# Cross attention of a decoder layer: probability transposes placed between the rounds of the next tile's scores

**Profiler page.** One profiled execution on the slowest core, in us unless ns is written; L12 is line 12 of the kernel. 1 busy time (PEld: TensorE's weight loads), 2 busy tenths in 40 slices (PEclk: granted clock), 3 DMA queues, 4 the chain that ended last, 5 costly groups with the idle time before them and its releaser, 6 DMA issues. The chain is left out here.

```text
span 911.1 us, 17898 instructions
## 1 busy us (share of the span) xinstructions
PE 788.7 (87%) x7084; PEld 593.2 (65%) x7084; DVE 571.1 (63%) x1068; ACT 265.7 (29%) x484; POOL 331.4 (36%) x420
## 2 busy tenths in 40 slices
PE   6889899898989968987899898568776999999995
PEld 3679786645444347964555556346545999999995
DVE  6546889998998964646767764487784421122225
ACT  3900000000000014523434444234444334444441
POOL 7214656665665734830112112245554000000002
PEclk9856989999999998979999999687895999999998
DMA  3000000000000057043778850000000000000001
GB/s 74 1 1 1 1 1 1 0 1 1 0 0 1 0 122 157 23 111 91 165 192 191 165 136 2 1 1 1 1 0 1 2 24 24 25 23 23 23 0 40
DMA packets 26613, 37.08 MB, mean 41 GB/s; under 512 B 12355, under 2 KB 21237, under 8 KB 26547
## 3 DMA queue, kind: packets, MB, share of 16 engines
q1 hardware_dynamic: 26547, 36.16, 17.0%
HBM read 34.32 MB, written 1.84 MB: 40 GB/s over the span
## 5 line engine op out<-in xcount | busy, mean ns | idle before, releaser
L407 POOL TENSOR_TENSOR early<-R 128x128 f32<-128x128 f32 (+6 forms) x112 | 169.0, 1509 | 121.4 <-DVE R L866 117.9
L1234 PE MATMUL ps<-early,head_win 128*128 128x64 f32 (+6 forms) x448 | 136.6, 433 | 13.9 <-DVE R L819 13.0
L1224 PE MATMUL ps<-R,blockones 128*128 128x8 f32 (+54 forms) x440 | 123.4, 407 | 17.8 <-DVE R L795 12.2
L1224 PEld LDWEIGHTS ps<-R,blockones 128*128 128x128 f32 x440 | 78.6, 215 | 59.3 <-DVE R L795 38.7
L1424 PE MATMUL ps<-w2r,R 128*112 128x128 f32 x1024 | 116.9, 273 | 0.0
L1424 PEld LDWEIGHTS ps<-w2r,R 128*112 128x112 f32 x1024 | 115.9, 177 | 1.4
L1234 PEld LDWEIGHTS ps<-early,head_win 128*128 128x128 f32 x448 | 80.9, 215 | 50.9 <-POOL early L407 18.7
L685 ACT ACTIVATE R<-ps,b1e 128x448 f32<-128x448 f32 x128 | 78.6, 635 | 110.7 <-PE ps L1411 110.7
L1115 DVE SCALAR_TENSOR_TENSOR v_nat<-ps,ew,v_nat 112x128 f32<-112x128 f32 x128 | 36.0, 344 | 113.8 <-PE ps L1424 104.1
L866 DVE TENSOR_TENSOR R<-R 128x16 f32<-128x16 f32 (+54 forms) x110 | 87.3, 794 | 4.0 <-DVE R L860 0.3
L860 DVE TENSOR_TENSOR R<-ps,R 128x16 f32<-128x16 f32 (+54 forms) x110 | 67.8, 616 | 24.1 <-PE ps L1224 23.9
(11 more groups left out here) (244 smaller groups left out, 1205.4 us busy)
## 6 DMA issues: line engine op xcount, KB each, us to landing
R<-in_ctx SPq DMA_DIRECT2D x16, 1344.0 KB
qtr<-qkeep SPq DMA_DIRECT2D x64, 56.0 KB, 3.9
R<-in_ctx SPq DMA_DIRECT2D x16, 156.0 KB
w1r<-in_L_ffn_W SPq DMA_DIRECT2D x8, 256.0 KB, 2.7
w2r<-in_L_ffn_W SPq DMA_DIRECT2D x8, 256.0 KB, 3.3
res<-in_x SPq DMA_DIRECT2D x1, 896.0 KB, 6.4
qkeep<-qx SPq DMA_DIRECT2D x8, 112.0 KB, 2.2
out<-v_nat SPq DMA_DIRECT2D x4, 224.0 KB, 2.5
```

Of the source, the lines that this page charges most:

```text
L407: nc.gpsimd.tensor_tensor(o, K[:, bs, 0:W], Q[:, bs, t:t + 1].broadcast_to([128, HB, W]), ALU.mult).then_inc(s_Tq, 1)
L1224: mm = pe.matmul(ps[:, 2 * half + c, 0:GB * t], blockones[:, :], Tw[:, half, c * GB * t:(c + 1) * GB * t], start=True, stop=True)
L1234: mm = pe.matmul(ps[:, 4 + 2 * half + c, 0:GB * W], head_win[:, (7 - t % T8) * H:(15 - t % T8) * H], Tq[:, half, t % 2, c * GB * W:(c + 1) ...
```

**Old kernel.**

| what | value |
|---|---|
| time, median of 3 runs | 910.83 us (909.68 to 916.69) |
| the profiled execution | 912.8 us, span 911.1 us |
| TensorE busy (whole span) | 788.7 us, 87% |
| VectorE / ScalarE / GpSimd busy | 571.1 / 265.7 / 331.4 us |
| stretch 480 to 500 us, inside the cross attention | TensorE 18.32, VectorE 14.01, ScalarE 8.62 us busy; granted clock 1.00 |
| products with the context (L1365) | 52.0 us busy, 48 groups of 16; 12.9 us idle before them, all ended by ScalarE's copy L627 |
| exponential (L658) | 24.7 us busy, mean 1542 ns, x16, then 192 ns each to read the accumulated sum |

**Task.**

```python
# x: (32, 56, 128), context: (32, 1500, 128)
x = layernorm(x + self_attention(x, ...))
q = x @ Wq.T + bq
k = context @ Wk.T + bk
v = context @ Wv.T + bv
w = softmax(q @ k.T / sqrt(128))       # (32, 56, 1500)
x = layernorm(x + w @ v)
x = layernorm(x + feed_forward_block(x, ...))   # attention + 8 experts, top 2
```

**Change tried.** The computation stays the same; only the order of instructions on three engines changes. On TensorE, the first and second group of probability transposes of tile i-1 move from behind the scores of tile i to between its rounds (behind rounds 0 and 1). On ScalarE, the copies of the turned probabilities are spread: the first goes ahead of the copy of the turned next-stage input, and the third goes ahead of the exponential of tile i, behind which it stood. On VectorE the second turn of tile i+1's context moves from behind the maximum (and its bias) of tile i to ahead of it.

```diff
--- before.py
+++ after.py
@@ -641,6 +641,9 @@
                         act.wait_ge(b_wv, j - 1)
                     nc.scalar.copy(oxT[:, j % 2, :].rearrange("p (b n) -> p b n", b=2),
                                    ps[:, 7, 128:256].rearrange("p (b n) -> p b n", b=2)[:, :, 0:NS]).then_inc(b_one, 1)
+                j = i - 1
+                if 0 <= j < NT:
+                    turned_probs(j, 0)
                 j = i - 3
                 if 0 <= j < NT:
                     act.wait_ge(b_ht, j + 1)
@@ -648,9 +651,8 @@
                                          scale=G1).then_inc(b_hte, 1)
                 j = i - 1
                 if 0 <= j < NT:
-                    turned_probs(j, 0)
-                if 0 <= j < NT:
                     turned_probs(j, 1)
+                    turned_probs(j, 2)
                 if i < NT:
                     act.wait_ge(b_nb, i + 1)
                     if i >= 2:
@@ -658,8 +660,6 @@
                     nc.scalar.activation(px[0:QP, i % 2].rearrange("p c (g n) -> p g c n", n=JL),
                                          ps[0:QP, 0:4, 0:SW].rearrange("p g (c n) -> p g c n", n=JL), ACT.Exp, bias=stat(i, NBI, 1, QP),
                                          scale=SCALE_D, accum_out=stat(i, DEN, 1, QP)).then_inc(b_exp, 1)
-                if 0 <= j < NT:
-                    turned_probs(j, 2)
 
             def upper_act(e, u):
 
@@ -951,6 +951,8 @@
                     dve.bn_stats(stat(j, ST1, 6), y).then_inc(b_st, 1)
                     dve.wait_ge(b_st, j + 1)
                     dve.bn_aggr(stat(j, MV1, 2), stat(j, ST1, 6)).then_inc(b_mv, 1)
+                if i + 1 < NT:
+                    turn(i + 1, 1)
                 if i < NT:
                     dve.wait_ge(b_sc, i + 1)
                     dve.tensor_reduce(stat(i, MX, 1, QP), ps[0:QP, 0:4, 0:SW], AX.XY, ALU.max).then_inc(b_mx, 1)
@@ -961,8 +963,6 @@
                     dve.wait_ge(b_m2, i + 1)
                     dve.tensor_scalar(stat(i, NBI, 1, QP), stat(i, M2, 1, QP), qball[:, i:i + 1], -SCALE_D,
                                       ALU.subtract, ALU.mult).then_inc(b_nb, 1)
-                if i + 1 < NT:
-                    turn(i + 1, 1)
                 if 0 <= j < NT:
                     dve.wait_ge(b_rs, j + 1)
                     if j >= 4:
@@ -1369,33 +1369,36 @@
                     mm.then_inc(b_pv, 1)
 
             def body_b(i):
-                for k in range(4):
-                    if i < NT:
-                        scores_b(i, k)
-                    j = i - 2
-                    if k == 0 and 0 <= j < NT:
-                        pe.wait_ge(b_on, j + 1)
-                        pe.transpose(ps[:, 7, 128:128 + QP], onx[:, j % 2, :], ident[0:QP, 0:QP]).then_inc(b_ont, 1)
-                    if k == 2 and 0 <= j < NT:
-                        pe.wait_ge(b_one, j + 1)
-                        pe.matmul(ps[0:TP, 7, 256:384], oxT[:, j % 2, :], xwvT[:, :], start=True, stop=True).then_inc(b_wv, 1)
-                    j = i - 3
-                    if k == 1 and 0 <= j < NT:
-                        pe.wait_ge(b_h, j + 1)
-                        if j >= 1:
-                            pe.wait_ge(b_hte, j)
-                        pe.transpose(ps[:, 6, 0:TP], stage[0:TP, j % 4, 2, :], ident[0:TP, 0:TP]).then_inc(b_ht, 1)
-                if i < NT:
+                live_i, p, q, r = i < NT, i - 1, i - 2, i - 3
+                if live_i:
+                    scores_b(i, 0)
+                if 0 <= q < NT:
+                    pe.wait_ge(b_on, q + 1)
+                    pe.transpose(ps[:, 7, 128:128 + QP], onx[:, q % 2, :], ident[0:QP, 0:QP]).then_inc(b_ont, 1)
+                if 0 <= p < NT:
+                    probs_b(p, 0)
+                if live_i:
+                    scores_b(i, 1)
+                if 0 <= r < NT:
+                    pe.wait_ge(b_h, r + 1)
+                    if r >= 1:
+                        pe.wait_ge(b_hte, r)
+                    pe.transpose(ps[:, 6, 0:TP], stage[0:TP, r % 4, 2, :], ident[0:TP, 0:TP]).then_inc(b_ht, 1)
+                if 0 <= p < NT:
+                    probs_b(p, 1)
+                if live_i:
+                    scores_b(i, 2)
+                if 0 <= q < NT:
+                    pe.wait_ge(b_one, q + 1)
+                    pe.matmul(ps[0:TP, 7, 256:384], oxT[:, q % 2, :], xwvT[:, :], start=True, stop=True).then_inc(b_wv, 1)
+                if live_i:
+                    scores_b(i, 3)
                     beyond_b(i)
-                j = i - 1
-                if 0 <= j < NT:
-                    probs_b(j, 0)
-                if 0 <= j < NT:
-                    probs_b(j, 1)
-                    outputs_b(j, 0)
-                    probs_b(j, 2)
-                    outputs_b(j, 1)
-                    outputs_b(j, 2)
+                if 0 <= p < NT:
+                    outputs_b(p, 0)
+                    probs_b(p, 2)
+                    outputs_b(p, 1)
+                    outputs_b(p, 2)
 
 
             def hidden(e, u, c):
```

**Outcome.** The edit cost 2.2% of the run time.

The changed kernel took 930.33 us, median of 4 runs (930.13 to 934.85), beside 911.6 us for the kernel before; the ratio is 1.0215, with a 95% interval of 1.0184 to 1.0246. The profiled execution took 930.2 us, span 928.5 us (before 912.8 and 911.1 us).

A forecast was written before the change was run, and what follows sets the result against it. TensorE was taken to bound the cross attention before the change, at 9.85 us a tile. After it, 5.45 + 5.85 = 11.3 us, 1.45 more, over fifteen rounds makes 22 us: 932.5 us, range 925 to 941.

The forecast's parts named there:

- The sum of the prediction: Cross attention, per tile: 5.45 + 5.85 = 11.3 us, 1.45 more than 9.85; fifteen rounds make 22 us.
- the two terms of a tile: Cross attention on TensorE: scores' start to end about 5.45 us; from there to the next scores about 5.85 instead of 5.50.
- the price of two groups of transposes: TensorE, cross attention: moving both groups between the rounds shortens the work behind the scores by 1.04 us and lengthens the scores.
- The other way that was named: VectorE, cross attention: second turn runs earlier, maximum not delayed; next scores about 4.2 us behind, tile 9.65 us, kernel 908 us.
- The third copy ahead of the exponential: ScalarE, cross attention: this copy is done before the bias and costs nothing.
- The short waits for copies ahead of the products: TensorE, cross attention: the change removes these waits, 12.9 us over the stage at most.

**Why the prediction was right, and which of its steps missed.**

The prediction was 932.5 us, 22 us slower, from 1.45 us a tile in fifteen rounds; measured were 930.33 us, 18.7 us slower. A tile is looked at in two stretches, from the start to the end of its scores (the first) and from there to the start of the next tile's scores (the second); before the change they took 4.36 and 5.50 us.

**The main cause.** The second turn of the next tile's context stands on VectorE directly behind the statistics of an older tile, which end when the scores end. So it takes its 1.75 us just when the maximum should start; the maximum starts 1.55 us behind the scores' end instead of 0.06, the exponential is as much later, and the next scores, which wait for it, start 5.58 us behind the last. Up to then TensorE has idled 2.11 us. The transposes that were taken out of this stretch lie in the first now, which takes 5.18 us instead of 4.36. Over the fourteen tiles from the third on that makes 11.8 of the 20.1 us by which the cross attention grew; 6.3 us are the lower clock in four tiles, and 2.15 us the scores of the second tile, which ran partly at the lower clock before, too. With the turn alone put back behind the maximum the kernel took 908.3 us (0.9958 of the kernel before, 0.9929 to 0.9987), 22 us less than the changed one, and the start of the next scores came 4.12 us behind the end of the last.

**The loss needs both parts.** With the turn in its new place but TensorE in its old order, the kernel took 913.9 us, no different from before (1.0007, 0.9979 to 1.0035): 4.36 + 5.57 us a tile. The late exponential fixes the length of the second stretch, whatever work TensorE has in it; TensorE's new order moves work out of it into the first. The sum of the prediction had it so, as 5.45 + 5.85 against 4.35 + 5.50.

**What missed: the two terms of a tile.** Start to end of the scores was forecast at 5.45 us and was 5.18 us; from there to the next start 5.85 us were forecast, and 5.58 measured. In the first, the price of two groups of transposes was taken as 1.04 us, the duration that the row of the kernel before shows from the first start to the last end (and 4.35 + 1.04 is 5.39; the rest up to 5.45 has no row behind it). Between the rounds a group moves the next round by 0.41 us only: the second round started 1.08 us behind the first before (494.02 and the row below), and 1.49 us after (493.90 and 495.39), as the group's last part overlaps with what follows.

```profile
495.10 0.90 PE L1334 MATMUL ps<-R,qtr 32*56 32x384 f32 x16
```

In the second, the turn starts 0.11 us before the scores' end, so the maximum starts 1.55 us behind it, not 1.78. A tile at full clock is 10.76 us instead of 11.3.

**What was not in the sum: the clock.** The prediction had all tiles at full clock. In the trace of the changed kernel four of fourteen tiles run partly at the lower clock and take about 1.6 us more each, 6.3 us together, about what the two terms were too large by (14 times 0.54 us, 7.6 us). So the total came out near by offsetting misses. A second trace of the same kernel has four such tiles again, and the kernel before, whose TensorE waits for 0.24 and 0.61 us a tile, has none:

```profile
499.58 1.09 PE L1365 MATMUL ps<-R 125*56 125x128 f32 x16 [0.24 <-ACT R L627]
502.86 1.09 PE L1365 MATMUL ps<-R 125*56 125x128 f32 x16 [0.61 <-ACT R L627]
```

With 1.7 us of unused products put into each wait, the slowed scores from the third tile on vanished from the trace (one second stretch fell to the lower clock, behind a pause of 1.69 us) and the mean granted clock of the stage rose from 0.94 to 0.97, though the medians, 928.1 us with the products and 930.1 us without, are too near each other for four runs to part them. With the same order on TensorE but waits of 0.65 us, the turn put back, no tile from the third on ran at the lower clock. What TensorE did before each fall in the changed kernel was the same in all tiles, 2.11 us of waiting in 10.76 us; which tiles it hits isn't explained by the runs. The Trainium skill, "TensorE: Matmul & The Clock Gate", section "What's actually happening", says that TensorE's clock is gated to 1.2 GHz or passed at 2.4 GHz by how busy the engine has been recently; the two traces with and without the added products agree.

**The other way that was named.** The prediction held that the turn might run earlier, while VectorE waits within the longer scores, and that VectorE's order speaks against it; then the kernel would end at 908 us, with 4.2 us to the next start. The order did rule. With both turns together ahead of the statistics, the next scores started 4.12 us behind the last and the kernel took 909.4 us (0.9964, 0.9935 to 0.9994).

**The third copy ahead of the exponential** cost nothing, as forecast: it took 0.56 us from 500.70 in a tile whose exponential started at 502.89, when the bias was ready. The short waits for copies ahead of the products, 12.9 us before, fell to one wait for another cause of 0.5 us; but with the next start held by the exponential they had nothing to give.

**The drain** gave back about 1.5 us, which wasn't in the sum: from the last scores' end to the first product of the next stage 12.20 us instead of 13.68.

**What to carry to other kernels.**

In a pipeline where one engine's next round waits for a chain on others, cut the tile at the event that starts the chain, and add up both pieces: work moved out of the piece that the chain fills saves nothing there and lengthens the other (by 0.82 us a tile here). Before an instruction is moved ahead in an engine's order, look at what that engine does at that moment: the same turn was free in a wait of VectorE some microseconds earlier and cost 1.46 us a tile (10.76 instead of 9.30) directly behind an instruction that ends with the scores. For work slipped between pipelined products take the distance of starts, not the duration of a row.

**What the runs showed of the hardware.**

From the third tile on, each fall of TensorE's clock to the lower level in these traces came behind a wait or a pause of TensorE of 1.69 to 2.11 us: four times in each of two traces of the changed kernel, where it waits 2.11 us in each 10.76 us, once behind a pause of 1.95 us in the kernel with both turns together, and once behind one of 1.69 us in the kernel with added products. Most waits of 2.11 us brought no fall, nor did a pause of 1.65 us in the kernel with the turn put back. Where waits and pauses stayed at 1.14 us or less, in the kernel before and in the one with TensorE's old order, there was none.

The three pauses are of TensorE waiting for nothing that the profile shows; behind the last of them the added products took 2.34 us instead of 1.70. None is seen in the changed kernel, where 2.11 us of waiting a tile could cover one. The traces hold one hint at the cause: TensorE went on 1.35 to 1.49 us behind the end of a 16 KB transfer of the profile's instruction queue q8 (at 509.37, 520.33 and 531.57 us; TensorE at 510.86, 521.68 and 532.95 us). But such a transfer passes about once a tile in all these kernels, mostly without a pause, and no run varied it, so the cause stays open.
